# Moving the second kernels' factors, their products, the adapter gathers and the first input load in a four-layer kernel

## The chip, the cores and the metric

One NeuronCore of a Trainium2 chip runs the whole program in one launch. The metric is the device time of that launch in microseconds (us), lower is better. The kernel is written by hand in Bass: every engine has its own list of instructions in a fixed order, and semaphores order the engines among each other. TensorE (PE) multiplies, VectorE (DVE) and ScalarE (ACT) do the elementwise work, GpSimd (POOL) a few small operations and the indirect loads (gathers), and SyncE (SP) issues nearly all other transfers.

## The reference

x has 64 requests, 32 channels and 512 columns (float32). Four layers follow each other, each of the form x + ffn(cond(x)):

- layer 0: a long convolution of each channel with a kernel that is computed from the parameters (32 kernels of 512 taps; 64 complex exponentials each), masked by the request's length; then layer norm, two linear layers with int8 fake quantization of rows and weights, and a gelu between them;
- layer 1: a linear layer with a top-2 mixture of 8 low-rank adapters, then a linear layer whose weight is the sum of eight signed bit planes;
- layer 2: a linear layer with a low-rank adapter that each request picks from 32 slots, then a linear layer with softmax-weighted low-rank experts;
- layer 3: a channel mix by one of 16 matrices of 32 x 32 that each request picks, then a linear layer with eight low-rank terms.

```python
    x = x + _L0_ffn_ref(_L0_cond_ref(x, ...), ...)
    x = x + _L1_ffn_ref(_L1_cond_ref(x, ...), ...)
    x = x + _L2_ffn_ref(_L2_cond_ref(x, ...), ...)
    x = x + _L3_ffn_ref(_L3_cond_ref(x, ...), ...)
```

## The kernel before, in words

The 32 channels are cut into four chunks of 8 channels, 512 tokens each, and a chunk's tokens into four row tiles of 128. Chunk 0 is run by lists of calls that are written out by hand for each engine (one list of names per engine, for instance the one that begins at L1105 for VectorE and at L1507 for TensorE); from chunk 1 on a loop runs two layers of one chunk beside the next chunk's layer 0, and after the loop the last layer runs for all chunks. Only the lists ahead of and within chunk 0 matter here.

The start does the following, and each engine does its part in the order of its list:

- **The convolution kernels.** VectorE computes angles and decays, ScalarE exponentials and sines. `factors(i, heads, n)` (L726) multiplies them on VectorE, `kernels(i)` on TensorE (L1224) forms the taps from the factors, `kernels(i)` on ScalarE (L463) copies them to SBUF, `kernel_skip(i, heads)` on VectorE (L734) adds the skip term once all copies of its heads are there, and `write_kernels` on SP (L304) writes them to DRAM, from where `load_toeplitz` (L272) reads them in Toeplitz form. The heads of chunk 0 go first (i = 0; 8 heads), the other 24 later (`factors(1, rest, ...)`, `kernels(1)` and `kernels(2)`, `kernel_skip(1, rest)`). The factors multiply by two small tiles, P2 and Q2, which lie in the tile `mid`.
- **The bit planes.** SP loads them in two halves, `masks_p` and `masks_n` (L301, L302). `w2(i)` on TensorE (L1191) sums them.
- **The input.** `load_x` (L264) brings the chunk of x for the convolution, `conv(c, j)` on TensorE.
- **Layer norm and quantization of a row tile j.** `masked_row` and `row_stats` on VectorE, `norms_of` on GpSimd (L373: an addition and a power for 1/sqrt), `norm` on VectorE (which waits for the broadcast rows gamma, beta and b1, loaded at L317), `t1` on ScalarE (rounding), `first_clip1` on VectorE, `i1` on ScalarE (to bf16 integers), a transpose by DMA (`turn_rows`, L283), `g1` on TensorE (the first linear layer), `scaled` on VectorE, `bias_of` on GpSimd (L382), `gelu` on ScalarE, `gelu_max` on VectorE, `t2`, `first_clip2`, `i2` and a transpose again, and `g2` on TensorE (the second linear layer, four products, g2(0,0) to g2(0,3)). `x1_sum` on VectorE (L876) adds the residual; `x1_hi` and `x1_low` split it into two halves of 16 bits for `first_main`, the first product of layer 1.
- **The weights.** `weight_scale(i)` on VectorE (L801) takes the row maxima of the two quantized weights, w1 (loaded at L298) and w3 (L319). `m1(k, m)` on TensorE multiplies the layer-1 weight with the planes' sum.
- **The gathers.** Each request's second adapter matrix is fetched by indirect DMAs that GpSimd issues (L399): eight gathers of 128 rows of 2 KB, into a part of `mid` that the bit planes occupied; so they wait for the last `w2`. Before, two of them follow each of the four bias additions.

`kernels(1)` and `kernels(2)` use the banks of the products m1(0,...) and m1(1,...), so they wait until these are split.

Of the kernel before, what the change touches and what calls it, by code (L numbers as in the profile page):

```python
# [52 lines left out]
def build(nc, xT, kin, consts, ints, masks_p, masks_n, w1, w3, rows, vecs, Wc1, Bl1, A1T, WrT,  # L53
# [6 lines left out]
    with ctx:  # L60
# [129 lines left out]
        P2, Q2 = mid(40, 2)[:, 0:32], mid(40, 2)[:, 32:64]  # L190
# [70 lines left out]
        def _(sp):  # L261
# [33 lines left out]
            load_x(0, first=True)  # L295
# [75 lines left out]
        def _(pl):  # L371

            def norms_of(c):  # L373
                for j in range(NJ):

                    pl.wait_ge(sem["var_ready"], c * NJ + (j + 1))
                    G.tensor_tensor(veps[:, j:j + 1], mv[:, j, 1:2], eps, ALU.add).then_inc(sem["eps_added"], 1)  # L377
                    pl.wait_ge(sem["eps_added"], c * NJ + (j + 1))
                    G.tensor_tensor(rstd[:, j:j + 1], veps[:, j:j + 1], mhalf, ALU.pow
                                    ).then_inc(sem["rstd_ready"], 1)  # L380
# [37 lines left out]
        def _(act):  # L418
# [227 lines left out]
            t2(0, 2), t2(0, 3), i2(2), i2(3), kernels(1), row_scales(0), kernels(2), m1_hi(2), x1_hi(0, 0)  # L646
# [21 lines left out]
        def _(v):  # L668
# [491 lines left out]
        def _(pe):  # L1160
# [202 lines left out]

            def first_main(o, k):

                pe.wait_ge(sem["x1_lo"], k + 1)
                pe.wait_ge(sem["m1_lo"], k + 1)
                if k == 0:
                    pe.wait_ge(sem["m1_lo"], o + 1)
                    if o < 2:  # L1370
                        pe.wait_ge(sem["k_copied"], o + 2)
                main(M1, xhl, (o,), (k,))

            def first_ranks():
                pe.wait_ge(sem["w_lo"], 2)
                pe.wait_ge(sem["x1_lo"], KD)
                rank_rows(0)

            def first_lora(o):
                pe.wait_ge(sem["hg_lo"], 1)  # L1380
                lora(BW, sem["z_ready"], (o,))

            def first_condition(o, k):

                pe.wait_ge(sem["x2_lo"], k + 1)
                if k == 0:
                    pe.wait_ge(sem["x2_ready"], o + 1)
                    pe.wait_ge(sem["w_lo"], 3)
                main(Wc, xhl, (o,), (k,))

            def first_own_ranks():
                pe.wait_ge(sem["x2_lo"], KD)
                own_ranks()

            def first_own_adapter(o):
                pe.wait_ge(sem["hbm_lo"], 1)
                pe.wait_ge(sem["bg_lo"], HC)
                own_adapter(o)

            def first_query(j, k):  # L1400

                if k == 0:
                    pe.wait_ge(sem["c_sum"], j + 1)
                    pe.wait_ge(sem["w_lo"], 4)
                pe.wait_ge(sem["c_lo"], k + 1)
                query_row(j, k)

            def first_experts():
                pe.wait_ge(sem["w_lo"], 5)
                pe.wait_ge(sem["c_lo"], KD)  # L1410
                expert_rows()

            def first_result(o):
                pe.wait_ge(sem["qk_ready"], o + 1)
                pe.wait_ge(sem["w_lo"], 6)
                pe.wait_ge(sem["c_lo"], KD)
                main(Wf, chl, (o,))

            def first_result_lora(o):
                pe.wait_ge(sem["hw_lo"], 1)  # L1420
# [219 lines left out]
```

## Time and profile before

| | us |
|---|---|
| median of 3 runs | 441.34 |
| lowest, highest | 440.08, 443.75 |
| the profiled execution | 442.66 |
| span of the profile | 440.8 |
| PE busy | 400.3 (91%) |
| DVE busy | 337.5 (77%) |
| ACT busy | 181.1 (41%) |
| POOL busy | 83.9 (19%) |
| mean granted TensorE clock | 0.986 |

The span is the time from the first to the last instruction that the profile shows on the core; the profiled execution's own time is 1.9 us longer. All times in the rows below are counted from the start of the span. DMA moves 45.04 MB in it, a mean of 102 GB/s.

### The profile page before, as it was taken

The page shows a single profiled execution, that of the slowest core. Times are in us where ns is not written, and L with a number is a line of the kernel's source. Part 1 is how long each engine was busy: PE and PEld are TensorE (multiplying, and loading weights), DVE is VectorE, ACT ScalarE, POOL GpSimd, SP SyncE. Part 2 cuts the span into 40 slices and gives each one's busy share as a digit, 9 for nine tenths or more (in the row PEclk, how much of TensorE's full clock was granted, in tenths as well). Part 3 has the DMA queues.
Part 4 walks back from the last instruction along what each step waited for, and adds up shares of the span by engine and source line. Part 5 has one row for each costly group of instructions (what it writes and reads, how often), then busy time and mean ns, then how long its engine had stood idle before and what let it go on. Part 6 is the DMA issues. An engine that isn't in the chain of part 4 may idle for free.

```text
span 440.8 us, 7802 instructions
## 1 busy us (share of the span) xinstructions
PE 400.3 (91%) x3016; PEld 207.8 (47%) x3016; DVE 337.5 (77%) x755; ACT 181.1 (41%) x289; POOL 83.9 (19%) x92
## 2 busy tenths in 40 slices
PE   0388796799989999999999999999999999999994
PEld 0244243354644555466465546545554655344441
DVE  7879997799977877798876779887778743565564
ACT  2748696546253641125564111656412153221211
POOL 0002185000111300110310012037710000034333
PEclk9999899999998999999999999999999999999999
DMA  7978648872010252201114120111330000098662
GB/s 226 420 218 330 144 126 173 299 247 69 1 25 15 25 150 75 95 2 27 25 25 144 71 95 0 24 24 34 97 109 0 1 1 1 0 192 167 160 151 95
DMA packets 57325, 45.04 MB, mean 102 GB/s; under 512 B 41264, under 2 KB 43344, under 8 KB 56656
## 3 DMA queue, kind: packets, MB, share of 16 engines
q1 hardware_dynamic: 56144, 42.28, 33.9%
q0 software_dynamic: 1152, 2.36, 2.1%
q8 instruction: 19, 0.31, 0.3%
q14 instruction: 10, 0.08, 0.1%
HBM read 30.92 MB, written 4.28 MB: 80 GB/s over the span
## 4 chain that ended last, share of the span: by engine, by line
PE 62%; DVE 21%; DMA 6%; ACT 4%; issue 4%; SPq 2%; POOL 1%; POOLq 0%; DVEq 0%; ACTq 0%
PE out L1169 35%; PE row L1169 9%; PE misc L1169 6%; PE row L1260 6%; PE row L1162 3%; DMA mid<-masks_n 3%; DVE mid L880 3%; DMA qT<-row_integers 3%; DVE mid L881 2%; DVE row_tiles L840 2%; DVE small L830 2%; ACT mid L526 1%; DVE row_tiles L839 1%; PE turned L1169 1%; DVE mid L890 1%
## 5 line engine op out<-in xcount | busy, mean ns | idle before, releaser
L1169 PE MATMUL row<-row_tiles,X 128*128 128x512 f16 x192 | 44.4, 380 | 1.1 <-DVE X L995 1.1
L1169 PE MATMUL out<-Wqk,mid 128*128 128x512 f16 x192 | 44.7, 387 | 0.4 <-DVE mid L963 0.2
L1169 PE MATMUL out<-mid,M 128*128 128x512 f16 x192 | 44.4, 380 | 0.5 <-DVE mid L890 0.3
L1169 PE MATMUL out<-mid,Wc 128*128 128x512 f16 x192 | 43.1, 380 | 0.0
L1169 PE MATMUL out<-mid,Wf 128*128 128x512 f16 x192 | 43.1, 379 | 0.0
L377 POOL TENSOR_TENSOR small<-small,cst 128x1 f32<-128x1 f32 x16 | 5.0, 312 | 190.5 <-DVE small L827 153.0
L414 POOL TENSOR_TENSOR mid<-mid,gamma_row 128x512 f32<-128x512 f32 x16 | 20.3, 1268 | 95.7 <-DVE mid L1148 95.7
L507 ACT ACTIVATE row_tiles<-row_tiles,cst,small 128x512 f32<-128x512 f32 x32 | 25.8, 806 | 25.1 <-DVE small L832 24.8
L385 POOL TENSOR_TENSOR row_tiles<-row_tiles,b_row 128x512 f32<-128x512 f32 x16 | 21.1, 1328 | 58.9 <-DVE row_tiles L870 58.8
L1260 PE MATMUL row<-toeplitz,x_in_chunk 128*64 128x512 f32 (+3 forms) x224 | 32.1, 437 | 0.0
L1169 PEld LDWEIGHTS row<-row_tiles,X 128*128 128x128 f16 x192 | 18.5, 98 | 24.7 <-DVE X L995 2.1
L1169 PEld LDWEIGHTS out<-Wqk,mid 128*128 128x128 f16 x192 | 18.7, 99 | 24.0 <-issue 1.7
L1169 PEld LDWEIGHTS out<-mid,M 128*128 128x128 f16 x192 | 17.8, 98 | 24.4 <-DVE mid L890 4.9
L1169 PEld LDWEIGHTS out<-mid,Wf 128*128 128x128 f16 x192 | 18.6, 98 | 20.8
L1169 PEld LDWEIGHTS out<-mid,Wc 128*128 128x128 f16 x192 | 18.1, 98 | 21.4 <-DVE mid L940 0.6
L1140 DVE SCALAR_TENSOR_TENSOR toeplitz<-row,toeplitz 128x512 f16<-128x512 f32 x16 | 11.1, 692 | 20.2 <-ACT toeplitz L664 20.2
L664 ACT ACTIVATE toeplitz<-row 128x512 f16<-128x512 f32 x16 | 9.6, 597 | 40.6 <-PE row L1169 40.6
L1260 PEld LDWEIGHTS row<-toeplitz,x_in_chunk 128*64 128x64 f32 x224 | 14.9, 137 | 18.5 <-issue 15.8
L830 DVE TENSOR_REDUCE small<-row_tiles 128x1 f32<-128x512 f32 x32 | 21.8, 683 | 2.0 <-ACT row_tiles L511 1.0
L1162 PE MATMUL row<-w1q,qT 128*128 128x512 bf16 x64 | 17.5, 403 | 4.6 <-DMA qT<-row_integers 4.6
L526 ACT ACTIVATE mid<-mid 128x512 f16<-128x512 f32 x16 | 10.0, 628 | 27.7 <-DVE mid L881 27.7
L1187 PE MATMUL out<-small,M 32*128 32x64 f16 x128 | 6.2, 213 | 16.5 <-ACT M L438 15.5
(244 smaller groups left out, 765.1 us busy)
## 6 DMA issues: line engine op xcount, KB each, us to landing
toeplitz<-s_kernels SPq DMA_DIRECT2D x14, 512.0 KB, 4.1
x_in_chunk<-xT SPq DMA_DIRECT2D x16, 256.0 KB, 5.1
out<-mid SPq DMA_DIRECT2D x16, 256.0 KB, 2.6
X<-w SPq DMA_DIRECT2D x2, 1024.0 KB, 10.8
mid<-masks_p SPq DMA_DIRECT2D x2, 1024.0 KB, 12.9
mid<-masks_n SPq DMA_DIRECT2D x2, 1024.0 KB, 15.3
Wf<-AsN SPq DMA_DIRECT2D x1, 1024.0 KB, 7.7
X<-Wc SPq DMA_DIRECT2D x1, 1024.0 KB, 10.0
```

Source lines behind the costliest of these rows:

```text
L385: G.tensor_tensor(YM[:, j, :], YM[:, j, :], bb1[:, :], ALU.add).then_inc(sem["v_ready"], 1)
L414: G.tensor_tensor(osb[:, t % 4, :], osb[:, t % 4, :], bb3[:, :], ALU.add).then_inc(sem["rows_biased"], 1)
L507: A(YM[:, j, :], YM[:, j, :], Id, bias=magic, scale=scale[:, j:j + 1]).then_inc(done, 1)
L526: A(xhl[:, 0, o, :], x1T[:, o, :], Cp, scale=SX1).then_inc(sem["x1_hi"], 1)
L664: A(phl[:, t % 2, 0, :], YB[t % 2][:, :], Cp, scale=1.0 / SW).then_inc(sem["p_hi"], 1)
L830: link(V.tensor_reduce(am[:, j:j + 1], YM[:, j, :], AX.X, ALU.max, apply_absolute_value=True))
L840: link(STT(YM[:, j, :], YM[:, j, :], rstd[:, j:j + 1], bet[:, :], Mu, A))
L880: link(STT(x1T[:, o, :], (YB[0], YB[1], U, TB)[o][:, :], wsc[:, 4 + o:5 + o], SB, Mu, Mu))
L1140: STT(phl[:, t % 2, 1, :], YB[t % 2][:, :], 1.0 / SW, phl[:, t % 2, 0, :], Mu, Su).then_inc(sem["p_lo"], 1)
L1162: return P.matmul(o, lhsT, rhs, start=start, stop=stop)
L1169: last = P.matmul(o, lhsT(a), rhs(b), start=start and n == 0, stop=stop and n == NP)
L1260: last = P.matmul(YB[j % 2][64 * s:64 * s + 64, 0:D - 128 * k], xTc[:, k, n:n + B], (first_toep[j] if first else toep[:, j % 2])[:, s, 128 ...
```

## The change

The diff reorders calls; no instruction of the arithmetic is added or removed.

- SP: the first `load_x` goes behind the zero row, w1 and the four loads of the bit planes.
- TensorE: the first kernels' products, `kernels(0)`, go ahead of `w2(0)`. The other heads' products, `kernels(1)` and `kernels(2)`, go from ahead of `row_scales(0)` to just ahead of the fourth second-layer product, g2(0,3). A helper leaves out waits for values that this list has already waited for.
- ScalarE: its copies `kernels(1)` and `kernels(2)` go behind `row_scales(0)` and `m1_hi(2)`.
- VectorE: `factors(1, rest, ...)` goes from ahead of `first_clip2(0)` to behind `first_clip2(3)`; `first_clip2(2)` goes ahead of the last `gelu_max`, `first_clip2(3)` behind `w_lo(0)`. `kernel_skip(1, rest)` keeps its place ahead of the first `x1_sum`.
- GpSimd: four gathers come first, then the norm terms of row tiles 0 and 1, the other four gathers, the norm terms of tiles 2 and 3, and then the bias additions without gathers between them. The wait for the broadcast rows goes from the start to the bias additions.
- P2 and Q2 lie in another tile, since `mid` is written again before the second factors now run.

```diff
-        P2, Q2 = mid(40, 2)[:, 0:32], mid(40, 2)[:, 32:64]
+        P2, Q2 = small[:, 0:32], small[:, 32:64]
...
-            load_x(0, first=True)
             sp.wait_ge(sem["zeros"], 1)
             sp.dma_start(ktoe[:, D:KPAD], zrow[0:T, :]).then_inc(sem["kd_written"], 16)
             sp.dma_start(w1n, w1.rearrange(kp, p=128)).then_inc(ld["w1"], 16)
@@
                 sp.dma_start(planes[:, 0, half], masks_p[:, half]).then_inc(sem["masks"][i], 16)
                 sp.dma_start(planes[:, 1, half], masks_n[:, half]).then_inc(sem["masks"][i], 16)
+            load_x(0, first=True)
...
-            pl.wait_ge(ld["rows"], 48)
-
-            norms_of(0)
             pl.wait_ge(sem["idx_ready"], 1)
             pl.wait_ge(sem["w2_ps"], KD)
-            for j in range(NJ):
-                bias_of(0, j)
-                for g in (2 * j, 2 * j + 1):
-                    pl.indirect_dma_start(bgs[:, g], None, Bs, bass.IndirectOffsetOnAxis(ap=bidx[:, g:g + 1], axis=0)
-                                          ).then_inc(sem["bg_gathered"], 16)
+            for g in range(4):
+                adapter_row(g)
+            norm_of(0, 0), norm_of(0, 1)
+            for g in range(4, HC):
+                adapter_row(g)
+            norm_of(0, 2), norm_of(0, 3)
+            pl.wait_ge(ld["rows"], 48)
+            biases_of(0)
             norms_of(1), biases_of(1)
...
-            t2(0, 2), t2(0, 3), i2(2), i2(3), kernels(1), row_scales(0), kernels(2), m1_hi(2), x1_hi(0, 0)
+            t2(0, 2), t2(0, 3), i2(2), i2(3), row_scales(0), m1_hi(2), kernels(1), kernels(2), x1_hi(0, 0)
...
-            gelu_max(0, 0), scaled(0, 2), clipped_weight(1, 3), gelu_max(0, 1), factors(1, rest, T - HC)
-            first_clip2(0), first_clip2(1), scaled(0, 3), m1_low(0), gelu_max(0, 2), gelu_max(0, 3)
-            first_clip2(2), first_clip2(3), m1_low(1), bw_low(), w_lo(0), m1_low(2), kernel_skip(1, rest)
+            gelu_max(0, 0), scaled(0, 2), clipped_weight(1, 3), gelu_max(0, 1)
+            first_clip2(0), first_clip2(1), scaled(0, 3), m1_low(0), gelu_max(0, 2), first_clip2(2), gelu_max(0, 3)
+            m1_low(1), bw_low(), w_lo(0), first_clip2(3), factors(1, rest, T - HC), m1_low(2), kernel_skip(1, rest)
             x1_sum(0, 0), x1_sum(0, 1), x1_low(0, 0), m1_low(3), x1_low(0, 1), x1_sum(0, 2), x1_sum(0, 3)
...
+            seen = {}
+
+            def reached(name, value):
+                if seen.get(name, 0) < value:
+                    pe.wait_ge(sem[name], value)
+                    seen[name] = value
+
             def first_main(o, k):
 
-                pe.wait_ge(sem["x1_lo"], k + 1)
-                pe.wait_ge(sem["m1_lo"], k + 1)
+                reached("x1_lo", k + 1)
+                reached("m1_lo", k + 1)
...
-            w2(0), kernels(0), w2(1), w2(2), weight_scales(), adapters(8), adapters(9), w2(3), conv(0, 0, True)
+            kernels(0), w2(0), w2(1), w2(2), weight_scales(), adapters(8), adapters(9), w2(3), conv(0, 0, True)
...
-            g1(0, 3), bw(2), bw(3), m1(3, 2), m1(2, 1), m1(2, 2), m1(2, 3), kernels(1), kernels(2)
-            row_scales(0), g2(0, 0, True), g2(0, 1, True), g2(0, 2, True), m1(3, 3), g2(0, 3, True)
+            g1(0, 3), bw(2), bw(3), m1(3, 2), m1(2, 1), m1(2, 2), m1(2, 3)
+            row_scales(0), g2(0, 0, True), g2(0, 1, True), g2(0, 2, True), m1(3, 3), kernels(1), kernels(2), g2(0, 3, True)
```

## Rows read from the trace of the kernel before

**Rows 1.** Stage: length; busy us of PE, PEld, DVE, ACT, POOL; clock; DMA share.
```profile
92.00:110.00 18.00, 18.00 (x120) 8.92 (x118) 17.59 (x51) 8.85 (x15) 0.76 (x2) 1.00 0.35 118
```

**Rows 2.** The chain that ended last, up to 95 us: start, length, what.
```profile
8.36 13.38 DMA mid<-masks_n
...
24.58 0.38 ACT BG L466
...
63.00 3.57 DVE Wc L729
...
68.22 0.35 DVE row_tiles L860
...
70.63 4.62 DMA qT<-row_integers
75.28 0.73 ACT row_integers L547
...
80.19 0.76 DVE mid L880
```

**Rows 3.** VectorE in order of time: start, length, instruction [idle before <- releaser].
```profile
20.85 0.29 DVE L732 TENSOR_TENSOR BG<-BG 128x128 f32<-128x128 f32 x1
...
24.99 0.22 DVE L736 SCALAR_TENSOR_TENSOR BG<-prm,cst,BG 16x8 f32<-16x8 f32 x1 [2.66 <-ACT BG L466]
...
39.18 0.75 DVE L839 SCALAR_TENSOR_TENSOR row_tiles<-row_tiles,small,gamma_row 128x512 f32<-128x512 f32 x1
...
44.94 2.28 DVE L805 TENSOR_REDUCE small<-X 128x4 f32<-128x2048 f32 x1
```

**Rows 4.** TensorE in order of time, plane products, kernels, g2, m1(3,3).
```profile
30.62 1.05 PE L1162 MATMUL out<-mid,small 128*32 128x512 fp8e4 x16
...
70.84 1.11 PE L1162 MATMUL out<-Wc,BG 128*16 128x32 f32 x32
74.72 0.63 PE L1162 MATMUL out<-Wc,BG 128*16 128x32 f32 x16 [2.78 <-DVE M L1098]
...
79.05 1.89 PE L1162 MATMUL row<-qT,w3q 128*128 128x512 bf16 x8 [2.61 <-DMA qT<-row_integers]
...
81.63 1.02 PE L1162 MATMUL out<-X 128*128 128x512 f32 x2
```

**Rows 5.** SyncE's queue in order of time: kernel write, b1 row, w3.
```profile
25.24 0.34 SPq L306 DMA_DIRECT2D s_kernels<-BG  x1
...
30.07 0.46 SPq L317 DMA_DIRECT2D b_row<-rows  x1
...
31.15 1.13 SPq L319 DMA_DIRECT2D X<-w  x1
```

**Rows 6.** DMA issues of these three: KB each, us from issue to landing.
```profile
s_kernels<-BG SPq DMA_DIRECT2D x1, 16.0 KB, 1.6
...
b_row<-rows SPq DMA_DIRECT2D x1, 256.0 KB, 7.8
...
X<-w SPq DMA_DIRECT2D x1, 1024.0 KB, 13.0
```

**Rows 7.** GpSimd's gathers by line: duration in ns min/median/max, first and last start.
```profile
L399 POOL DMA_INDIRECT mid<-Bs,small x8: 946/984/2306, 57.3 to 72.3; - x8
```

**Rows 8.** DMA queues (packets, MB, share): 58 to 76 us, then 32 to 42 us.
```profile
q0 software_dynamic: 640, 2.10, 42.5%
...
q1 hardware_dynamic: 2009, 3.89, 103.8%
```

**Rows 9.** ScalarE in order of time: the rounding of the second tile, t2(0,1).
```profile
65.24 0.81 ACT L507 ACTIVATE row_tiles<-row_tiles,cst,small 128x512 f32<-128x512 f32 x1
```

**Rows 10.** The page's costliest groups: count | busy, mean ns of one | idle before.
```profile
L507 ACT ACTIVATE row_tiles<-row_tiles,cst,small 128x512 f32<-128x512 f32 x32 | 25.8, 806 | 25.1 <-DVE small L832 24.8
L385 POOL TENSOR_TENSOR row_tiles<-row_tiles,b_row 128x512 f32<-128x512 f32 x16 | 21.1, 1328 | 58.9 <-DVE row_tiles L870 58.8
...
L830 DVE TENSOR_REDUCE small<-row_tiles 128x1 f32<-128x512 f32 x32 | 21.8, 683 | 2.0 <-ACT row_tiles L511 1.0
```

More of the change, by code:

```diff
@@ L371, in _, with norm_of, adapter_row @@
         def _(pl):
+            def norm_of(c, j):
+                pl.wait_ge(sem["var_ready"], c * NJ + (j + 1))
+                G.tensor_tensor(veps[:, j:j + 1], mv[:, j, 1:2], eps, ALU.add).then_inc(sem["eps_added"], 1)
+                pl.wait_ge(sem["eps_added"], c * NJ + (j + 1))
+                G.tensor_tensor(rstd[:, j:j + 1], veps[:, j:j + 1], mhalf, ALU.pow
+                                ).then_inc(sem["rstd_ready"], 1)
             def norms_of(c):
                 for j in range(NJ):
[L376 to L380, printed above, removed]
+                    norm_of(c, j)
+            def adapter_row(g):
+                pl.indirect_dma_start(bgs[:, g], None, Bs, bass.IndirectOffsetOnAxis(ap=bidx[:, g:g + 1], axis=0)
+                                      ).then_inc(sem["bg_gathered"], 16)
             def bias_of(c, j):
@@ L1362, in lora @@
                         ).then_inc(done, 1)
+            seen = {}
[3 more added lines that the diff above has]
+                    seen[name] = value
             def first_main(o, k):
[L1366 to L1367 removed]
+                reached("x1_lo", k + 1)
+                reached("m1_lo", k + 1)
                 if k == 0:
[L1369 removed]
+                    reached("m1_lo", o + 1)
                     if o < 2:
[L1371 removed]
+                        reached("k_copied", o + 2)
                 main(M1, xhl, (o,), (k,))
             def first_ranks():
[L1375 to L1376 removed]
+                reached("w_lo", 2)
+                reached("x1_lo", KD)
                 rank_rows(0)
             def first_lora(o):
[L1380 removed]
+                reached("hg_lo", 1)
                 lora(BW, sem["z_ready"], (o,))
             def first_condition(o, k):
[L1385 removed]
+                reached("x2_lo", k + 1)
                 if k == 0:
[L1387 to L1388 removed]
+                    reached("x2_ready", o + 1)
+                    reached("w_lo", 3)
                 main(Wc, xhl, (o,), (k,))
             def first_own_ranks():
[L1392 removed]
+                reached("x2_lo", KD)
                 own_ranks()
             def first_own_adapter(o):
[L1396 to L1397 removed]
+                reached("hbm_lo", 1)
+                reached("bg_lo", HC)
                 own_adapter(o)
@@ L1402, in first_query @@
                 if k == 0:
-                    pe.wait_ge(sem["c_sum"], j + 1)
-                    pe.wait_ge(sem["w_lo"], 4)
-                pe.wait_ge(sem["c_lo"], k + 1)
+                    reached("c_sum", j + 1)
+                    reached("w_lo", 4)
+                reached("c_lo", k + 1)
                 query_row(j, k)
             def first_experts():
-                pe.wait_ge(sem["w_lo"], 5)
-                pe.wait_ge(sem["c_lo"], KD)
+                reached("w_lo", 5)
+                reached("c_lo", KD)
                 expert_rows()
             def first_result(o):
-                pe.wait_ge(sem["qk_ready"], o + 1)
-                pe.wait_ge(sem["w_lo"], 6)
-                pe.wait_ge(sem["c_lo"], KD)
+                reached("qk_ready", o + 1)
+                reached("w_lo", 6)
+                reached("c_lo", KD)
                 main(Wf, chl, (o,))
             def first_result_lora(o):
-                pe.wait_ge(sem["hw_lo"], 1)
-                pe.wait_ge(sem["w_lo"], 7)
+                reached("hw_lo", 1)
+                reached("w_lo", 7)
                 lora(Bm, sem["r_ready"], (o,))
```

## The prediction, made before the change was run

> **What bounds the kernel now.** I read the stages first, then the chain of waits, then one engine after another up to 92 us, because every edit of the diff lies before that time. From 92 to 110 us TensorE is busy for the whole stretch [rows 1], and the loop behind it has the same body as before. So a delay or a lead that reaches the start of the first full products (about 84 us) is carried to the end, and the question is what the start-up gains or loses.
>
> In the start-up the chain runs like this [rows 2]: the first half of the sign planes lands (8.36 + 13.38 = 21.74 us), the first kernels' products run behind it, ScalarE copies them, and VectorE is on the chain almost without a break until the second kernels' factors. These take VectorE from 63.00 to 68.22 us. Only then does it clip the second-layer rows, ScalarE turns them into integers, the transposes carry them to qT (4.62 us), and the last integer row ends at 75.28 + 0.73 = 76.01 us. VectorE's first sum of the new x starts at 80.19 us. From there the chain goes through VectorE to TensorE.
>
> **Part 1, the first kernels' products ahead of the sign planes.** The factors end at 20.85 + 0.29 = 21.14 us, and kernel_skip ran at 24.99 us, after 2.66 us of idle time on VectorE [rows 3]. Without the planes ahead of them the products start at 21.2 us; eight heads take 0.63 to 1.1 us [rows 4] and the copy 0.38 us [rows 2], so the skip comes at about 22.7 us: 2.2 us earlier. VectorE has its next reductions at once, so up to 2.2 us of lead are there to be handed on. Moving x behind the planes costs nothing: the first convolution is the first to read it, and the kernel write and the Toeplitz load, which that needs too, come behind x on the same queue and cover it. SP issues the planes earlier and x later, and is done long before the write at 25.24 us [rows 5].
>
> What follows the skip is a row of transfers on one queue: the write of the kernels (1.6 us), the four Toeplitz loads, three broadcast rows, Wc1 and w3 [rows 5, 6]. The write is issued 2.2 us earlier, but exactly the same bytes (planes, w1 and x) stand ahead of it in its queue as before. So its landing comes between 0 and 2.2 us earlier; I take 0.5 us, nearer to nothing, because the bytes decide.
>
> **Part 2, the gathers.** They stood between the bias additions at 57 us and later. Now four of them start as soon as the sign planes have been used (about 29.5 us: VectorE's low half of the adapters is 2.2 us earlier, the last plane products, which ended at 30.62 + 1.05 us, follow it [rows 4]), and four more behind the second row's norm, near 39 us. A gather takes GpSimd 0.95 to 2.31 us [rows 7], so the first four sit in front of the first norm until about 35 us (39 us at the worst price), before VectorE can use it. That wait on GpSimd's own queue is covered.
>
> The transfers are not. All eight moved 2.10 MB in 640 packets together with the transposes around them, for 42.5% of 18 us on 16 engines: 7.65 us, 0.96 us each [rows 8]. Where they go now, the queue of SP already keeps the engines at 103.8% for ten microseconds, at 3.89 MB, 0.39 MB/us [rows 8]. A gather brings 2.10 / 8 = 0.26 MB; at that rate it takes 0.67 us of the same engines. No row shows gathers beside plain loads, so I bound it: nothing if they fit into gaps, 0.96 us each if they cost what they cost at 58 to 76 us. I take 0.67 us, since the loads that they meet are the row at hand. Eight of them: 5.4 us (0 to 7.7).
>
> Who is late: first the broadcast rows, which landed at 30.07 + 7.8 = 37.9 us [rows 5, 6] and are wanted by norm at 39.18 us [rows 3]; four gathers (2.7 us) less 0.5 put them at 40.1 us, about 0.9 us behind. Then w3. It landed at 31.15 + 13.0 = 44.15 us, and weight_scale(1) took it at 44.94 us [rows 3, 5, 6], with 0.8 us to spare. With eight gathers ahead and 0.5 us of lead it lands at 44.15 + 5.4 - 0.5 = 49.05 us. VectorE waits there in order, with the third and fourth row tile, the clips and the maxima queued behind it: 49.05 - 44.94 = **4.1 us late**, which includes the 0.9. From there to 63 us VectorE has no idle time that could take it up.
>
> The Trainium skill (DMA: Bandwidth & Descriptors, section Anatomy of one DMA) gives for a DMA from GpSimd about 2.0 us fixed plus bytes over 436 GB/s. By that, as an estimate, a gather's moving part would be 0.60 us, eight would be 4.8 us and the total below 0.6 us less; the trace's own 0.67 is used.
>
> **Part 3, the factors behind the clips.** In the clock of before (the shift above comes on top): the clips no longer stand behind 5.22 us of factors, but the new limit is near. The rounding of the second tile, t2(0,1), starts at 65.24 us behind ScalarE's own list [rows 9], ends at 66.05, and VectorE waits for it. Then one thing after the other: clip 0.35 [rows 2], scaled 0.7, the bias on GpSimd 1.33 [rows 10] (GpSimd now goes at once, its gathers are gone), gelu, bw_hi and t2(0,2) at 0.81 each, clip 0.35, the last maximum 0.68 with two small steps of 0.15, t2(0,3) 0.81, and two integer rows at 0.73 [rows 2, 10]. The step of scaled is an estimate from the reduction over the same 512 columns. Sum: 66.05 + 8.41 = 74.5 us, against 76.01. So of 5.22 us only **1.5 us** come out; 0 and 5.2 are the ends.
>
> The factors themselves (5.22 us, less without GpSimd's additions beside them) fit behind the last clip, where VectorE waited for transposes and g2: no cost by themselves. Their products cost. The order of VectorE has kernel_skip(1) ahead of the first sum of the new x, and kernel_skip waits for both copies. Before, all that was over when g2 began at 79.05 us, and the sum started 1.14 us after it. Now g2 begins at 77.55 us, and ahead of the sum stand on TensorE three of its four products (79.05 to 81.63: 2.58 us), m1(3,3) (1.02), the products of 24 heads (1.11 and 0.63) [rows 4], then a copy (0.38) [rows 2] and the skip (0.22) [rows 3]: 5.94 us. The sum starts at 83.49 instead of 80.19 us: **3.3 us late**. Behind the waiting kernel_skip are all of VectorE's sums and low halves, and behind these TensorE's first full products. SP's write of the second kernels, and the weights and chunk loads behind it, also go some 4 us later, but the chunk's convolution is itself shifted and keeps its distance.
>
> The rest (P2 and Q2 in another tile, waits on values already reached left out) changes no row that TensorE waits for: nothing, at most tenths.
>
> **Sum.** 4.1 + 3.3 = 7.4 us. The profiled execution took 442.66 us (span 440.8), 1.3 us above the median of 441.34; on it that is 450.1, on the median **448.7 us**.
>
> **The rivals.**
> (a) *The gathers find room* (not slower). Place: 29 to 49 us. It decides if w3 is there by the time VectorE gets to it. For it: the slow share of the Toeplitz reads may leave gaps, and only packets in flight are counted, not bytes at a ceiling. Against: 103.8%. Price: 4.1 becomes up to -2.2 (the skip's lead goes through), and the total is -2.2 + 3.3 = +1.1: 442.4 us, no change that can be measured. Chance 0.15.
> (b) *The whole of it comes through*: as (a), and also the clip chain gives all of its 5.2 us, because ScalarE is not late with t2(0,1) and GpSimd's additions are quicker alone. Then -2.2 + 3.3 - 3.7 = -2.6: 438.7 us; more only with something that the trace does not show. Chance 0.10.
> (c) *Each gather costs 0.96 us*: w3 lands at 51.3, 6.4 us late, total 9.7: 451.0 us. Chance 0.12.
> (d) *GpSimd is slow in writing the gathers.* Its slowest gather, 2.31 us [rows 7], ran beside the 3.57 us multiplication of VectorE [rows 2], and the moved gathers meet long multiplications as well. At 2.31 us and a gap of 0.3 each, the second four start late and two of them miss w3: 6 x 0.67 - 0.5 - 0.8 = 2.7 us, total 6.0: 447.3 us. Chance 0.13. The Trainium skill states such a rule in SBUF — State Buffer, section SBUF: two separate sides: while VectorE holds the port that the two share, GpSimd cannot write descriptors.
> My forecast has 0.50.
>
> **Numbers.** Beyond 1% (4.4 us; less can't be told from no change here) slower: the forecast, (c) and (d), less a small part of the forecast's lower edge: 0.70. Within 1%: (a), most of (b) and that edge: 0.22. Faster by over 1%: 0.08. Range: from near (a), 441, to above (c), 452.5.
>
> **What would show it.** On VectorE an idle time ahead of the second weight_scale, ended by the w3 load, near 4 us; a wait ahead of the first norm for the broadcast rows. Both landings of that queue late by several us with the gathers' packets between them. The rounding chain ending its integer rows about 1.5 us earlier relative to it. An idle time of some 5 us on VectorE ahead of kernel_skip(1), ended by ScalarE's copy, and the first sum of x some 7 us later than 80.19. If w3 lands before VectorE arrives, part 2 is wrong; if g2 starts more than 3 us earlier in that clock, part 3's chain is.

## The result and the profile after

The changed kernel takes **450.62 us** (median of 4 runs, 449.08 to 452.44) and the kernel before, run beside it, 440.71 us (4 runs, 438.58 to 443.75). The ratio is 1.0221, with an interval of 1.0184 to 1.0258: slower, as forecast (448.7), and by 2 us more. Whether it is slower by more than 2% the interval leaves open. The profiled execution of the changed kernel is its shortest, 449.08 us with a span of 447.3 and a mean granted clock of 0.970. Nearly all lines of the changed file stand seven lower, so L736 of before is L743 here.

VectorE of the changed kernel in order of time (start, length, instruction, idle time ahead of it and what ended it), against [rows 3] and the last line of [rows 2]:

```profile
22.61 0.22 DVE L743 SCALAR_TENSOR_TENSOR BG<-prm,cst,BG 16x8 f32<-16x8 f32 x1 [0.34 <-ACT BG L473]
...
39.91 0.75 DVE L846 SCALAR_TENSOR_TENSOR row_tiles<-row_tiles,small,gamma_row 128x512 f32<-128x512 f32 x1
...
46.95 2.29 DVE L812 TENSOR_REDUCE small<-X 128x4 f32<-128x2048 f32 x1 [1.08 <-DMA X<-w]
...
65.60 0.75 DVE L877 SCALAR_TENSOR_TENSOR row_tiles<-row,small,sw_row 128x512 f32<-128x512 f32 x1 [0.54 <-PE row L1169]
...
78.54 1.75 DVE L736 TENSOR_TENSOR Wc<-Wc,Wqk 128x1536 f32<-128x1536 f32 x1
...
89.59 0.25 DVE L743 SCALAR_TENSOR_TENSOR BG<-prm,cst,BG 16x24 f32<-16x24 f32 x1 [7.04 <-ACT BG L473]
89.76 0.73 DVE L887 SCALAR_TENSOR_TENSOR mid<-row,small,mid 128x512 f32<-128x512 f32 x1
```

The first skip is 2.4 us earlier, the second weight_scale 2.0 us later behind a wait for w3, the third row tile's scaling 4.6 us later (61.04 before), and the first sum of the new x 9.6 us later, behind 7.04 us of idle time ahead of kernel_skip(1). So the loss is made in three places: up to w3, between w3 and the third row tile, and between g2 and the sum. TensorE of the changed kernel in order of time, against [rows 4]:

```profile
31.04 4.07 PE L1267 MATMUL row<-toeplitz,x_in_chunk 128*64 128x512 f32 x16 [1.75 <-issue]
35.37 2.38 PE L1267 MATMUL row<-toeplitz,x_in_chunk 128*64 128x512 f32 x16
...
82.55 3.08 PE L1169 MATMUL row<-qT,w3q 128*128 128x512 bf16 x7 [4.33 <-DVE M L1105]
...
86.61 1.02 PE L1169 MATMUL out<-X 128*128 128x512 f32 x2
87.56 1.57 PE L1169 MATMUL out<-Wc,BG 128*16 128x32 f32 x48
...
93.39 7.42 PE L1176 MATMUL out<-mid,M 128*128 128x512 f16 x27 [3.29 <-DVE mid L897]
```

The products of 24 heads now stand behind g2 and m1(3,3), as the change says. What was not in my sum is the length of the first lines behind idle time: 16 matmuls of a convolution take 4.07 us where the next 16 take 2.38, g2 takes 3.08 us (1.89 before), and the first main products 7.42 (6.13 before). The stretches of the two kernels (length; busy time of PE, PEld, DVE, ACT, POOL with counts; granted clock; DMA share; GB/s) say the same. First the kernel before, then the changed one:

```profile
44.00:58.00 14.00, 11.45 (x43) 4.50 (x42) 13.41 (x28) 9.92 (x16) 4.15 (x6) 0.80 0.56 123
...
84.00:93.00 9.00, 8.53 (x71) 4.96 (x70) 8.93 (x12) 7.96 (x9) 0.00 (x0) 1.00 1.03 353
```

```profile
44.00:58.00 14.00, 10.74 (x42) 3.98 (x43) 11.03 (x25) 7.95 (x14) 4.07 (x7) 0.66 1.05 217
...
84.00:93.00 9.00, 5.94 (x61) 2.98 (x60) 3.34 (x6) 2.21 (x5) 0.00 (x0) 0.88 0.70 239
```

In 44 to 58 us the DMA engines are nearly twice as busy as before: the gathers, and what they pushed there. The DMA issues of that time in the changed kernel (KB each, us from issue to landing), against [rows 6]:

```profile
X<-w SPq DMA_DIRECT2D x1, 1024.0 KB, 15.7
...
b_row<-rows SPq DMA_DIRECT2D x1, 256.0 KB, 9.3
s_kernels<-BG SPq DMA_DIRECT2D x1, 16.0 KB, 4.1
w1q<-mid SPq DMA_TRANSPOSE x1, 9.0
```

The write of the kernels takes 4.1 us instead of 1.6 and lands at 22.86 + 4.1 = 27.0 us, when it landed before (25.24 + 1.6 = 26.8). w3 takes 2.7 us more than the 13.0 of [rows 6]. The last line is the transposes of the quantized w1, which took 4.4 us before: the first linear layer waits for them.

### The profile page after: what moved, and what is told of

The parts are those of the page before. It is cut to its first block, busy times and chain, and to the rows that moved or that the text cites. A ratio compares the mean times of both kernels' runs of the same rounds, so it can differ in the third digit from the quotient of the medians.

```text
span 447.3 us, 7764 instructions
## 1 busy us (share of the span) xinstructions
PE 404.8 (90%) x3011; PEld 211.1 (47%) x3016; DVE 336.0 (75%) x755; ACT 181.2 (41%) x289; POOL 83.0 (19%) x92
## 4 chain that ended last, share of the span: by engine, by line
PE 71%; DVE 14%; DMA 4%; ACT 4%; issue 4%; SPq 1%; POOL 1%; POOLq 0%; DVEq 0%
PE out L1176 38%; PE row L1176 8%; PE row L1267 7%; PE misc L1176 6%; PE row L1169 5%; PE out L1169 3%; DMA X<-Wc 3%; DVE mid L887 2%; DVE mid L888 2%; ACT mid L533 1%; PE turned L1176 1%; DVE mid L997 1%; DMA s_kernels<-BG 1%; PE misc L1320 1%; ACT mid L566 1%
## 5 line engine op out<-in xcount | busy, mean ns | idle before, releaser
L1176 PE MATMUL out<-mid,M 128*128 128x512 f16 x192 | 45.7, 388 | 3.5 <-DVE mid L897 3.3
L1176 PE MATMUL out<-Wqk,mid 128*128 128x512 f16 x192 | 43.4, 379 | 0.4 <-DVE mid L970 0.2
L1267 PE MATMUL row<-toeplitz,x_in_chunk 128*64 128x512 f32 (+3 forms) x224 | 33.8, 454 | 1.8 <-issue 1.8
L1267 PEld LDWEIGHTS row<-toeplitz,x_in_chunk 128*64 128x64 f32 x224 | 15.9, 141 | 21.0 <-issue 18.8
L533 ACT ACTIVATE mid<-mid 128x512 f16<-128x512 f32 x16 | 10.1, 630 | 26.4 <-DVE mid L888 26.4
L1169 PE MATMUL out<-X 128*128 128x512 f32 x32 | 17.7, 673 | 3.3 <-DMA X<-Wc 3.3
```

What stands on the lines that cost most here:

```text
L533: A(xhl[:, 0, o, :], x1T[:, o, :], Cp, scale=SX1).then_inc(sem["x1_hi"], 1)
L1169: return P.matmul(o, lhsT, rhs, start=start, stop=stop)
L1176: last = P.matmul(o, lhsT(a), rhs(b), start=start and n == 0, stop=stop and n == NP)
L1267: last = P.matmul(YB[j % 2][64 * s:64 * s + 64, 0:D - 128 * k], xTc[:, k, n:n + B], (first_toep[j] if first else toep[:, j % 2])[:, s, 128 ...
```

## Experiments

Each kernel was timed 6 to 12 times beside the kernel before, which had medians of 441.15, 441.2 and 440.92 us in the three groups of runs. All ratios are to it. Each trace is one execution; those of the changed kernel and of part 2 alone are the fastest of theirs. Cut code lines are marked with dots.

### The three parts alone

Part 1: only the kernels ahead of the planes and the input behind them.

```diff
-            w2(0), kernels(0), w2(1), ...
+            kernels(0), w2(0), w2(1), ...
```

> Only the start is changed: the first kernels' products ahead of the planes' sum, the input load behind the planes; gathers, factors and kernels as before. Theory (three separate parts): kernel_skip(0) comes at 22.6 us, 2.4 us earlier than before, but the kernel write still lands near 27.0 us behind the same bytes, so norm(0,0) starts within 1 us of 39.2 us and the time is that of before, 439.5 to 442 us. Rival (the start is what costs, through TensorE's idle time ahead of the first convolution and the lower clock behind it): 3 us or more slower, 444 us.

440.15 us, ratio 0.9984 (0.9961 to 1.0007): not to be told from no change. Part 2: only GpSimd's list.

```diff
-            norms_of(0)
...
+            for g in range(4):
+                adapter_row(g)
+            norm_of(0, 0), norm_of(0, 1)
+            for g in range(4, HC):
+                adapter_row(g)
+            norm_of(0, 2), norm_of(0, 3)
...
```

> Only the gathers and norm terms on GpSimd are moved as in the change; all else as before. Theory: four gathers stand ahead of w3 (0.67 us each), the other four ahead of w1's transposes and the first rows' transposes, so VectorE is 4 to 5 us late by its second maximum of the gelu (62.95 us before) and the time is 444 to 446 us. Rival (the whole loss is the wait of the first sum of x): 441 to 442 us, with the second weight_scale within 1 us of 44.9 us.

444.38 us, ratio 1.0077 (1.0049 to 1.0106). Part 3: factors, clips, products of the second kernels; the lines are VectorE's, and the products on TensorE and their copies on ScalarE move as in the change.

```diff
-            ... gelu_max(0, 1), factors(1, rest, T - HC)
-            first_clip2(0), ...
...
+            ... w_lo(0), first_clip2(3), factors(1, rest, T - HC), m1_low(2), kernel_skip(1, rest)
```

> Only the factors, the clips and the products of the other 24 heads are moved as in the change, with P2 and Q2 in the other tile. Theory: the integer rows end 1.2 to 1.5 us earlier than 76.0 us, but the first sum of x waits for the products, copies and the skip and starts 3.3 to 5 us later than 80.2 us: 444 to 446 us. Rival (all of the loss is here): 449 to 451 us. Rival (the gathers are the loss, the wait is hidden): 441 us or below.

446.43 us, ratio 1.0123 (1.0091 to 1.0155). Parts 1 and 2 together:

> The first and the second part of the change together (kernel block of chunk 0 ahead of the planes, input load behind them, gathers and norms on GpSimd as changed), the factors and products of the second kernels as before. Alone the two measured 0.9984 and 1.0077 of the kernel before. Theory 1 (they add up): 0.9984 times 1.0077 is 1.006, about 443.9. Theory 2 (with the kernel block earlier the gathers fall on a worse moment, and the 2 us by which the whole change is slower than the sum of its parts come from this pair): about 445.5 to 446, with TensorE's first convolution of row tile 0 at 4 us instead of 2.4 and w1's transposes again over 9 us.

444.04 us, ratio 1.0079 (1.0051 to 1.0108): the first theory's time, with a first convolution of 2.38 us, though w1's transposes took 12.1 us in its trace as the second has it. 1.0079 times 1.0123 is 1.0203, inside the interval of the whole change. So the parts add up within what these runs can tell: part 1 next to nothing, parts 2 and 3 some 3.4 and 5.4 us.

### Part 2: which gathers, and how many bytes

Both edits are shown against part 2 alone.

```diff
-            for g in range(4, HC):
-                adapter_row(g)
...
-            biases_of(0)
+            bias_of(0, 0), bias_of(0, 1), bias_of(0, 2)
+            adapter_row(4), adapter_row(5)
+            bias_of(0, 3)
+            adapter_row(6), adapter_row(7)
```

> The kernel before with the column norms as in the change and only the first four adapter gathers moved ahead of w3; the other four stand again between the third and the fourth bias product and behind the fourth, where the kernel before has them. Theory (the second four gathers do most of the harm, because their packets meet the transposes of w1): w3 still lands about 2 us later than before, at about 15 us from its issue, but the first transposes of w1 land in 4 to 5 us as before instead of the 10.0 us with all eight gathers moved, and the total is about 442.0, which is 1 us over the kernel before and 2.5 us below the 444.4 with all eight moved. Rival (what was put ahead of w3 is the whole loss): w3 decides, the transposes land late as well because they wait for w3's bytes, and the total stays at 444.4.

```diff
-                pl.indirect_dma_start(bgs[:, g], ...
+                pl.indirect_dma_start(bgs[:, g, 0:128], ...
...
-        "Bs": i["L2_cond_lora_Bs"].reshape(SLOTS * R, D),
+        "Bs": i["L2_cond_lora_Bs"].reshape(SLOTS * R * (D // 128), 128),
```

> The run with the gathers moved alone, with each of the eight gathers fetching a quarter as many bytes: 512 bytes to each of its 128 rows instead of 2 KB (three quarters of every adapter row are left out of the computation). The number of gathers, of their descriptors and of GpSimd's instructions is unchanged. Theory (the loss comes from the bytes and the time that they hold the queues): w3 lands 1.5 us earlier than with whole rows, w1's transposes land in about 5 us, total about 441.5. Rival (the loss comes from the number of packets that are mixed with the transposes, whatever their size): the transposes still land in 9 us or more and the total stays at 444 or above.

With the second four back the kernel takes 442.81 us, ratio 1.0040 (1.0014 to 1.0066); with all eight moved and a quarter of the bytes (the kernel leaves out three quarters of every adapter row) 438.26 us, ratio 0.9937 (0.9909 to 0.9964), faster than the kernel before. VectorE of the run with all eight whole gathers, and then that of the run with four, at weight_scale(1) (44.94 us and no wait in [rows 3]):

```profile
47.58 2.29 DVE L812 TENSOR_REDUCE small<-X 128x4 f32<-128x2048 f32 x1 [1.79 <-DMA X<-w]
```

```profile
45.86 2.29 DVE L813 TENSOR_REDUCE small<-X 128x4 f32<-128x2048 f32 x1 [1.29 <-DMA X<-w]
```

And the DMA issues of w1's transposes, with all eight, with four, and with eight quarters:

```profile
w1q<-mid SPq DMA_TRANSPOSE x1, 10.0
```

```profile
w1q<-mid SPq DMA_TRANSPOSE x1, 4.8
```

```profile
w1q<-mid SPq DMA_TRANSPOSE x1, 4.9
```

Two things are shown. The four gathers ahead of w3 cost a wait of 1.3 us; the second four add about as much to the total (1.6 us, at the edge of what these runs tell apart), mostly by another road: w3 takes 16.4 instead of 15.7 us, but w1's transposes land 5 us later, while the data of these four pass. With the first four alone the transposes do not land late, though w3 does, so it is not w3's bytes that hold them. And it is not the number of gathers or of GpSimd's instructions: as many gathers with a quarter of the bytes do neither. Bytes and packets are not told apart by this, as the profile shows 256 packets for the eight quarters and 640 for the eight whole gathers. The DMA queues of the kernel before in 44 to 50 us and of the changed one in 46 to 55 (packets, MB, share of 16 engines) have the size of it:

```profile
q1 hardware_dynamic: 3989, 1.23, 91.9%
```

```profile
q1 hardware_dynamic: 3969, 1.23, 97.4%
q0 software_dynamic: 218, 0.68, 23.3%
```

SP's queue moves the same 1.23 MB. Before, its packets hold the 16 engines for 5.5 us (91.9% of 6 us); beside 0.68 MB of gathers they hold them for 8.8 us. The Trainium skill (DMA: Bandwidth & Descriptors, section Issuing engines are not separate DMA queues) says that DMAs of all issuing engines run on the same 16 engines and interleave; these rows agree, with 3.3 us as the price here.

That the quarter gathers beat the kernel before must have another cause: their third row tile is scaled at 61.17 us, no earlier than before (61.04), and the second-layer products begin 2.6 us earlier (76.43 against 79.05). One candidate lies between the two, and the next run takes it by itself.

### GpSimd's bias beside VectorE's product

In the kernel before, the largest product of the second kernels takes VectorE 3.57 us [rows 2]; in the traces of all thirteen other kernels it takes 1.75 to 1.85. In twelve of these no bias sum of GpSimd begins beside it.

```diff
-                for g in (2 * j, 2 * j + 1):
+                for g in ((0, 1), (), (2, 3), (4, 5, 6, 7))[j]:
```

> The kernel before with one thing changed: GpSimd's gathers 2 and 3 of the eight stand behind the third bias sum instead of the second, and 4 to 7 behind the fourth. The third bias sum then runs before VectorE's first factor product of the second kernels and not beside it. Theory (in the kernel before that product takes 3.56 us only because GpSimd's bias sum runs beside it; in six other runs it took 1.75 to 1.85): it takes 1.85, the fourth row tile is scaled 1.7 us earlier, the second-layer products come 1.5 to 2 us earlier, total about 439.5. Rival (the product is slowed by the gathers' writing, or what is gained is lost to the later gathers): product 3 us or more, or total within 1 us of before.

441.33 us, ratio 1.0002 (0.9981 to 1.0022): the product does what the theory says and the total does what the rival says. VectorE, GpSimd and TensorE of this run in order of time:

```profile
62.90 1.85 DVE L729 TENSOR_TENSOR Wc<-Wc,Wqk 128x1536 f32<-128x1536 f32 x1
```

```profile
61.75 1.38 POOL L385 TENSOR_TENSOR row_tiles<-row_tiles,b_row 128x512 f32<-128x512 f32 x1 [0.58 <-DVE row_tiles L870]
63.29 2.30 POOL L399 DMA_INDIRECT mid<-Bs,small  x1 [0.16 <-issue]
```

```profile
78.94 2.90 PE L1162 MATMUL row<-qT,w3q 128*128 128x512 bf16 x8 [4.30 <-DMA qT<-row_integers]
```

The product ends at 64.75, which is 1.62 us behind the end of the bias sum (63.13), and the gather behind it, 0.95 us at its shortest, ends 0.84 us after the product. GpSimd of the kernel before, around the product that began at 63.00 and ended at 66.56 us:

```profile
62.69 0.95 POOL L399 DMA_INDIRECT mid<-Bs,small  x1 [0.30 <-issue]
63.66 1.28 POOL L385 TENSOR_TENSOR row_tiles<-row_tiles,b_row 128x512 f32<-128x512 f32 x1
65.09 2.31 POOL L399 DMA_INDIRECT mid<-Bs,small  x1 [0.16 <-issue]
```

Here too the product ends 1.62 us behind the bias sum, and the gather 0.84 us behind the product. In part 1 alone the two met as well, and there the bias sum was the one that waited (GpSimd; VectorE had begun the product at 62.14 us and ended it at 63.90):

```profile
62.80 2.23 POOL L385 TENSOR_TENSOR row_tiles<-row_tiles,b_row 128x512 f32<-128x512 f32 x1
```

So the one seems to wait for the other to end, and is shown as busy while it waits. The bias began 0.66 us after the product's start in both traces, and what decides which of them waits is not shown. The Trainium skill (SBUF — State Buffer, section SBUF: two separate sides) has this as an exclusive lock on the port pair that VectorE and GpSimd share, held for a whole instruction; the constant 1.62 and 0.84 us agree with that. The same section gives the pair to whichever instruction starts first; by the starts shown here that holds in part 1 alone and not in the kernel before, where the product starts first and waits.

The 1.7 us then reached the integer rows, but not the second-layer products: these begin at 78.94 us (79.05 before), with 4.30 us of waiting for the last transposes instead of 2.61 [rows 4]. The later gathers now met those: from 62 to 82 us the integer rows' transposes land in a median of 5.1 us, in 3.7 before, and in 2.4 in the run with quarter gathers, which has no gather left at that time and waits 1.57 us. So it is most likely the same collision once more; the two versions below, which differ by this order alone, bear it out.

### Part 3: the granted clock

Into the run of part 3 alone go two stretches of matmuls whose results nobody uses, ahead of g2 and of the first main products:

```diff
-            row_scales(0), g2(0, 0, True), ...
+            row_scales(0), warm(YB[0], "g1_scaled", NJ, 16), g2(0, 0, True), ...
+            warm(ZB[2], "m1_lo", 3, 13)
             first_main(2, 0), ...
```

> The run with the factors, clips and products moved alone, with two stretches of matmuls whose results are not used put on TensorE: 16 ahead of the first second-layer product, while it waits for the last transposes of the integer rows, and 13 ahead of the first main products, while it waits for the second block's sum. Both write banks whose next product begins a new sum. Theory (part of this change's loss is the low granted clock behind TensorE's idle time): the second-layer products take their 1.7 us instead of 2.8 and the 48 main products about 6.1 us instead of 8.8, as in the kernel before, and the total falls from 446.4 to about 443.5, with the 3 us of later sums left as the rest of the loss. Rival (the late sums alone are the loss, and the clock's share is covered by later waits): no change from 446.4.

441.84 us, ratio 1.0020 (0.9992 to 1.0047), 4.6 us below part 3 alone. TensorE without and then with the unused matmuls:

```profile
77.79 2.78 PE L1162 MATMUL row<-qT,w3q 128*128 128x512 bf16 x7 [4.58 <-DVE M L1098]
...
88.05 8.76 PE L1169 MATMUL out<-mid,M 128*128 128x512 f16 x27 [3.29 <-DVE mid L890]
```

```profile
77.16 1.89 PE L1162 MATMUL row<-qT,w3q 128*128 128x512 bf16 x8 [1.53 <-DMA qT<-row_integers]
...
86.53 6.12 PE L1169 MATMUL out<-mid,M 128*128 128x512 f16 x27 [0.48 <-DVE mid L890]
```

The same 27 matmuls take 8.76 us behind 3.29 us of idle time and 6.12 us behind unused matmuls. The granted clock in the two stretches shown is 0.60 and 0.68 without the unused matmuls, and 1.00 and 1.00 with them. That the total fell by 1.7 us more than expected comes later: the query products are still 2.7 us behind the kernel before (128.20 against 125.51), chunk 1's first linear layer only 0.6 (131.62 against 131.02), for a reason told below. And in the changed kernel itself:

> The changed kernel with the two stretches of unused matmuls of the run c_warm: 16 ahead of the first second-layer product and 13 ahead of the first main products. Theory (the low granted clock behind TensorE's idle time carries over half of the loss of the third part, in the whole change too): the second-layer products take 1.9 instead of 3.1 us, the first sum starts about 6 us behind them instead of 7.2, the first main product 6.1 instead of 7.4 us, and the total falls by 3.5 to 4.5 us, from 450.6 to about 446.5. Rival (in the whole change the late gathers have already moved everything, and the clock's share is covered): less than 1 us.

446.74 us, ratio 1.0126 (1.0093 to 1.0158): 3.9 us less than the changed kernel, with 1.89 us for g2, 5.75 from there to the sum and 6.12 for the main products, as expected. The clock is a large part of the third part's loss in both. One more run moves the blocking skip:

```diff
-            ... m1_low(2), kernel_skip(1, rest)
-            x1_sum(0, 0), x1_sum(0, 1), x1_low(0, 0), ...
+            ... m1_low(2)
+            x1_sum(0, 0), x1_sum(0, 1), kernel_skip(1, rest), x1_low(0, 0), ...
```

> The changed kernel with one call moved: kernel_skip(1) stands behind the second sum of x on VectorE and no longer ahead of the first. Theory: the first sum starts 1.2 us after g2 begins instead of 7.2 us, so some 5 to 6 us come back: 445 us, still 4 us slower than before by the gathers. Rival (all of the loss is the wait): 441 us. Rival (the wait is hidden and the gathers are the loss): 450 us, no change from the changed kernel.

447.42 us, ratio 1.0130 (1.0098 to 1.0163): 3.2 us under the changed kernel, where 5 to 6 were expected. VectorE in order of time, in its slowest execution (449.76 us):

```profile
87.73 0.75 DVE L887 SCALAR_TENSOR_TENSOR mid<-row,small,mid 128x512 f32<-128x512 f32 x1 [1.33 <-PE row L1169]
...
93.45 0.25 DVE L743 SCALAR_TENSOR_TENSOR BG<-prm,cst,BG 16x24 f32<-16x24 f32 x1 [2.48 <-ACT BG L473]
```

The sum now follows g2 (86.42 us) by 1.3 us instead of 7.2, so it was the skip that blocked it; but the skip now blocks the low half behind it. In this trace w1's transposes took 15.0 us and the third row tile came 8.4 us late, against 9.0 and 4.6 in the changed kernel, though both have the same lists up to there. The size of that collision varies from execution to execution.

### Two versions meant to beat both

The first keeps part 1 and the clips, splits the factors on VectorE and leaves products, skip and gathers where they were; the second adds the order of gathers from above.

```diff
-            ... gelu_max(0, 1), factors(1, rest, T - HC)
...
+            first_clip2(0), factors(1, rest, T - HC), first_clip2(1), scaled(0, 3), ...
+            m1_low(1), gelu_max(0, 3), first_clip2(2), factor_rows(rest, T - HC), first_clip2(3), ...
```

> A version built from the parts: the kernel before with the kernel block of chunk 0 ahead of the mask planes and the first input load behind the planes (the part that measured 0.9984), the gathers where they were, the second kernels' factors cut in two on VectorE (their short multiplications behind the first clip of the last row tile, the rest behind the third clip, so that the clips of the last row tile come about 2 us earlier), and nothing else moved: the products of the second kernels, their copies and the skip stay in their old places. Theory (the clip chain is worth its lead as long as nothing is put between the second-layer products and the first sums): integer rows end 1.5 to 2 us earlier, the second-layer products and the sum follow by as much, total about 438.5. Rival (the factors, now later, hold the second kernels' products and with them the skip or the main products): sum no earlier, total 440 to 442.

> The version best1 with the order of GpSimd's gathers of pool_order: kernel block ahead of the planes, input load behind them, second kernels' factors cut in two on VectorE, gathers 2 to 7 later. Theory: best1 has the short product already, so only the gathers' distance from the last integer rows' transposes can add: 0 to 1 us under best1, about 439. Rival (the last four gathers, now behind the fourth bias sum, delay the weights that are loaded at 77 to 83 us): equal to or slower than best1's 439.9.

439.85 us, ratio 0.9973 (0.9943 to 1.0002), and 440.35 us, ratio 0.9992 (0.9962 to 1.0021). By their ratios both lie over 2% below the changed kernel. Neither is shown faster than the kernel before, and the two are not told apart. In the first version's trace g2 and the first sum come 2.5 us earlier than before (76.58 and 77.72 us), as its theory has it, but by the ratio the total is only 1.2 us lower. For the second version the late gathers do meet something, though not the weights that its rival names: its g2 waits 3.69 us for the last transposes, that of the first version 1.43.

## Why the prediction was right, and where it was not

**Sign and size.** Slower by 7.4 us was forecast and 9.9 measured. The mechanisms of parts 2 and 3 were the ones named; the sizes of their terms were off in both directions, and that the total came within 2 us of the forecast is in part luck: the cost in w1's transposes and that of the low clock were not in my sum, and neither was what comes back at chunk 1.

**Part 1.** The skip came at 22.61 us (22.7 forecast). Of its lead I gave the landing 0.5 us and it got none here: 27.0 against 26.8. In part 1 alone it got 0.4 (22.81 + 3.6 = 26.4) and norm came at 38.31 us, 0.9 us earlier; but the run of part 3 alone with the unused matmuls, whose lists are those of before up to there, has norm at 38.23, so a lead of this size is not told from the spread between executions. The 0.9 us that I expected from late broadcast rows is not seen in this trace: norm has no idle time ahead of it at 39.91 us. It is 0.73 us late all the same, behind the first convolution at the low clock (granted 0.58). In the run of part 1 alone the convolution took 2.37 us.

**Part 2, a term that one trace understates, and a term left out.** I put all eight gathers ahead of w3, at 0.67 us each. In the profiled execution of the changed kernel w3 takes only 2.7 us longer (15.7 - 13.0), and VectorE is 2.0 us late and not 4.1. There the second four start behind the second row's norm terms, which ended at 41.86 us and not near 39, as the first convolution was slow; 1.56 of the 2.10 MB had moved when w3 landed. But that execution is the odd one. In the three other traces with the same lists up to there (parts 1 and 2 together, the changed kernel with unused matmuls, and with the late skip) the convolution takes 2.37 or 2.38 us, the second four start at 38.77, 38.82 and 39.35 us, norm waits 0.28 to 0.82 us for the broadcast rows, and w3 takes 17.8, 17.7 and 17.8 us. VectorE waits there as forecast, and is 3.3 to 3.6 us late:

```profile
48.23 2.29 DVE L812 TENSOR_REDUCE small<-X 128x4 f32<-128x2048 f32 x1 [3.98 <-DMA X<-w]
```

```profile
48.52 2.29 DVE L812 TENSOR_REDUCE small<-X 128x4 f32<-128x2048 f32 x1 [3.84 <-DMA X<-w]
```

```profile
48.53 2.29 DVE L812 TENSOR_REDUCE small<-X 128x4 f32<-128x2048 f32 x1 [4.68 <-DMA X<-w]
```

So the term of w3 holds in three traces of four, a little too large. Its price holds too: with the first four gathers alone w3 takes 15.7 us, 2.7 more for four, 0.68 each. By the 0.60 us a gather that I estimated from the Trainium skill (DMA: Bandwidth & Descriptors, section Anatomy of one DMA) it would be 2.4; the trace's 2.7 decides. What I left out is where the second four go next: into w1's transposes. In the profiled execution that cost another 2.6 us, so that the third row tile's 4.6 us looks like the 4.1 forecast and is another sum; in the three other traces that tile is 5.1, 5.2 and 8.4 us late. The row that had the price was [rows 8]: 0.96 us a gather among transposes against 0.67 among loads; I used it as a bound for all eight instead of asking which transfers the last four would meet. Rival (d) had gathers missing w3, but because GpSimd would be slow in writing them, and let them cost nothing afterwards. The gathers of the changed kernel (duration in ns min/median/max, first and last start), against [rows 7]:

```profile
L386 POOL DMA_INDIRECT mid<-Bs,small x8: 942/977/2191, 30.2 to 45.9; - x8
```

One was slow, the median is as before. The rule behind that rival does act in this kernel, but on VectorE's product in the kernel before: moving the gathers also took that bias sum away from the product, a gain of 1.7 us that stood in [rows 2] and that I did not count. Part 3, which moves the product itself, would have had it too.

**Part 3.** The clip chain gave 1.1 us of lead in the changed kernel (integer rows end at 79.44 against 76.01, behind a shift of 4.56) and 1.2 in part 3 alone, where 1.5 was forecast. That the first sum hangs on kernel_skip(1) was right. The distance from g2 to the sum was to be 5.94 us; it was 7.2, and 6.6 in part 3 alone. With the unused matmuls it was 5.74 and 5.75 (82.90 - 77.16 in part 3 alone, 88.56 - 82.81 in the changed kernel). So the count of instructions was right at the full clock, and the term that was missing is the low clock behind TensorE's own idle time: 1.3 us up to the sum, and 1.3 (2.6 in part 3 alone) in the first main products behind it.

**"Carried to the end" was not quite right.** At the query products the changed kernel is 10.2 us behind (135.73 against 125.51), at the end 6.4 in this pair of traces. It comes back at one place, chunk 1's first linear layer; TensorE before and then after:

```profile
131.02 1.34 PE L1162 MATMUL row<-w1q,qT 128*128 128x512 bf16 x4 [2.04 <-DMA qT<-row_integers]
...
134.71 1.19 PE L1162 MATMUL row<-w1q,qT 128*128 128x512 bf16 x4
...
139.62 1.03 PE L1162 MATMUL row<-w1q,qT 128*128 128x512 bf16 x4
```

```profile
139.15 1.04 PE L1169 MATMUL row<-w1q,qT 128*128 128x512 bf16 x4
141.31 1.03 PE L1169 MATMUL row<-w1q,qT 128*128 128x512 bf16 x4
...
146.06 1.03 PE L1169 MATMUL row<-w1q,qT 128*128 128x512 bf16 x4
```

The wait of 2.04 us is gone, and from the first to the third line it takes 6.91 us instead of 8.60. The second part is the profiled execution of before alone: part 1 alone takes 6.92, and that execution is 1.3 us over the median of its group (442.66 against 441.34). The first part is common: the transposes land in 4.1 to 4.5 us in before and the seven runs that wait here, and in 2.4 us in the changed kernel and five others. In each of the first eight an instruction packet (queue q8, 0.02 MB) lies in that stretch, and in none of the other six; but the longer stretch has more room for one, and in four of the six a packet follows within 4.6 us of the issue. Whether it holds the transposes up, or both follow from something else, was not tried and stays open, as does what makes w1's transposes take 9 us in one trace and 15 in another.

## What to carry to other kernels

Before a transfer is moved, list what else the engines carry at the time it would really start, and price it by the row with that company: the same gather cost 0.68 us of w3's landing among plain loads (2.7 us for four) and, in the changed kernel, 1.2 us among w1's transposes (4.6 us while the 1.05 MB of four passed). Do not size a wait by one trace: the same lists gave 1.08 us ahead of the second weight_scale in one execution and 3.84 to 4.68 in three. A wait that leaves TensorE idle can cost the wait and then the low clock behind it, so count both; work that nobody needs can show how much the clock is. And an instruction that is twice as long as its twins in other stretches has a neighbour on another engine: look there first, but follow the gain to the next wait before counting it.

## What was not expected of the hardware

- Gathers beside DMA transposes: w1's transposes landed in 4.4 us with no gather in flight, and in 9.0, 10.0, 12.0, 12.1 and 15.0 us in five kernels in which the 1.05 MB of four gathers passed meanwhile. In the three longest w3 landed 5.8 to 6.3 us behind the transposes' issue, so part of the time may be w3's.
- After 3.29 to 4.58 us of idle time TensorE went on for a while at the lower of its two levels, 1.2 instead of 2.4 GHz: 27 matmuls in 8.76 instead of 6.12 us, at a granted clock of 0.68 over the stretch instead of 1.00. The length of the idle time alone does not tell it: after 3.69 us in the second version meant to beat both the eight products of g2 took their 1.89 us, at 1.00.
- VectorE's product of 128x1536 took 3.57 us where GpSimd's bias sum got in ahead of it and 1.75 to 1.85 us elsewhere; where the product got in first, the bias took 2.23 us instead of 1.28 and a gather 2.3 instead of 0.95.
